# Splitting the power of the middle norms, turning rows before the rows of norms, and moving an addition to GpSimd

**Profile.** The page is one execution under the profiler, slowest core; times in us unless marked ns, Lnnn a source line. Parts: engine busy times, 40 slices in busy tenths (PEclk is TensorE's granted clock), DMA queues, the critical chain, the costliest instruction groups (busy, mean ns, idle before and its releaser), DMA issues.

```text
span 222.5 us, 3891 instructions; the slowest of 8 cores (218.6 to 222.5 us)
## 1 busy us (share of the span) xinstructions
PE 202.0 (91%) x1497; PEld 131.9 (59%) x1497; DVE 113.3 (51%) x311; ACT 92.5 (42%) x166; POOL 37.0 (17%) x99
## 2 busy tenths in 40 slices
PE   3995799999959999999999889798999999998994
PEld 1642357633434556699799448464574556654994
DVE  5259479598976324332720425739488621136200
ACT  3040767000125699555455173203721237512551
POOL 8760004220104354202000200130000000020000
PEclk9999999999995899999999999678888568888888
DMA  2687000000000000000000000000000000000000
GB/s 60 126 238 233 0 3 0 3 0 0 0 0 3 0 3 1 3 0 4 0 0 0 3 0 0 3 0 0 0 1 3 0 0 3 4 0 0 0 3 24
DMA packets 4026, 4.02 MB, mean 18 GB/s; under 512 B 1828, under 2 KB 3496, under 8 KB 3752
## 3 DMA queue, kind: packets, MB, share of 16 engines
q1 hardware_dynamic: 4008, 3.77, 6.4%
HBM read 3.64 MB, written 0.13 MB: 17 GB/s over the span
## 4 chain that ended last, share of the span: by engine, by line
PE 69%; DVE 18%; ACT 5%; issue 3%; DMA 1%; POOL 1%; DVEq 0%; ACTq 0%
PE score L1179 10%; PE work L951 8%; PE work L1079 5%; DVE row_max L1381 5%; PE score L1144 5%; PE score L1107 5%; PE score L1117 5%; PE work L857 3%; PE work L885 2%; PE work L866 2%; PE work L848 2%; PE score L1079 2%; PE work L858 2%; PE work L859 2%; PE work L834 2%
## 5 line engine op out<-in xcount | busy, mean ns | idle before, releaser
L726 ACT ACTIVATE pT<-score 128x768 f32<-128x768 f32 (+2 forms) x40 | 30.9, 849 | 43.4 <-PE score L1144 34.6
L1381 DVE TENSOR_REDUCE row_max<-score 128x2 f32<-128x512 f32 (+3 forms) x48 | 39.1, 863 | 15.1 <-PE score L1117 11.0
L1079 PE MATMUL work<-mask_q,ident_b 128*128 128x512 bf16 x101 | 31.1, 448 | 2.9 <-DVE rope_b_k L1360 1.9
L1179 PE MATMUL score<-w,hid 128*128 128x128 f32 x192 | 31.6, 290 | 0.1
L1179 PEld LDWEIGHTS score<-w,hid 128*128 128x128 f32 x192 | 26.7, 201 | 0.8 <-ACT hid L815 0.5
L815 ACT ACTIVATE hid<-work,b 128x256 f32<-128x256 f32 x38 | 18.0, 474 | 17.5 <-PE work L859 17.4
L621 POOL TENSOR_SCALAR_AFFINE_SELECT pT<-pT 128x256 f32<-128x256 f32 x32 | 12.3, 412 | 53.3 <-ACT pT L726 53.3
L1079 PEld LDWEIGHTS work<-mask_q,ident_b 128*128 128x128 bf16 x101 | 11.1, 116 | 14.9 <-issue 6.3
L951 PE MATMUL work<-pT,v 128*32 128x256 f32 (+3 forms) x320 | 19.0, 375 | 0.1
L1144 PE MATMUL score<-qs,ks 32*128 32x256 f32 (+3 forms) x160 | 16.3, 332 | 0.7 <-DVE row_max L1381 0.5
L1107 PE MATMUL score<-ks,qs 32*128 32x256 f32 (+3 forms) x96 | 16.8, 432 | 0.0
(11 more groups left out here) (249 smaller groups left out, 312.9 us busy)
## 6 DMA issues: line engine op xcount, KB each, us to landing
hid<-in_W1T SPq DMA_DIRECT2D x1, 1024.0 KB
w<-in_W2T SPq DMA_DIRECT2D x1, 1024.0 KB, 10.3
x_rows<-in_x SPq DMA_DIRECT2D x1, 256.0 KB, 2.9
cos<-in_cos SPq DMA_DIRECT2D x1, 256.0 KB, 4.0
sin<-in_sin SPq DMA_DIRECT2D x1, 256.0 KB, 4.0
own_cos<-in_own_cos SPq DMA_DIRECT2D x1, 128.0 KB, 9.8
own_sin<-in_own_sin SPq DMA_DIRECT2D x1, 128.0 KB, 9.8
pick_own<-in_pick_own SPq DMA_DIRECT2D x1, 128.0 KB, 8.7
```

Of the source, the lines that this page charges most:

```text
L726: nc.scalar.activation(dst, src, ACT.Exp, scale=SCALE).then_inc(sc_free[i].sem, 1)
L1079: pe.matmul(bank[:, :], ident_b[:, :], mask_q[:, :], start=True, stop=True)
L1179: last = pe.matmul(accum_y[:, t * P:(t + 1) * P], hid[:, c % 4, t * P:(t + 1) * P], w2[:, c, :], start=False, stop=(c == NCH - 1 and t == ...
L1381: ins = V_.tensor_reduce(row_max[:, item, qt, 2 * at:2 * at + 2], SC[i][:, :, to:to + keys_seen(item, qt)], AX.X, ALU.max)
```

**Timings so far.**

| | before |
|---|---|
| median of 3 runs | 226.05 us (224.73 to 226.9) |
| the profiled execution's own time | 224.28 us |
| span of its slowest core (core 1) | 222.5 us |
| spans of the eight cores | 218.6 to 222.5 us |
| mean granted TensorE clock of the cores | 0.898 to 0.914 |
| busy: TensorE, VectorE, ScalarE, GpSimd | 91%, 51%, 42%, 17% |

**Task.**

```python
x = x + 0.5 * ffn(_layernorm(x))
y = _layernorm(x)                       # "the middle norms"
norms = norm(y, axis=-1)
sim = (y @ y.T) / maximum(norms[:, :, None] * norms[:, None, :], 1e-8)
x = x + (softmax(sim) @ y + y)
x = x + 0.5 * ffn(_layernorm(x))
```

**Change tried.** The power of the middle stage becomes two powers of four columns, the first asked for as soon as its own input is there. In the list of events the normalisation and T_U now stand ahead of RROW, and 14 filler products stand before T_U where 15 stood before RROW. GpSimd adds mid_u to x in one operation, and VectorE adds the divided attention to that sum in place, so its own addition to x and the buffer between are gone.

```diff
--- before.py
+++ after.py
@@ -123,7 +123,7 @@
 
 
 
-MID = ("mid_moments", "rnorm", "mid_norm", "RROW", "T_U", "pairs", "DOTS0", "DOTS1", ("esim", 0), "DOTS2",
+MID = ("mid_moments", "mid_norm", "T_U", "rnorm", "RROW", "pairs", "DOTS0", "DOTS1", ("esim", 0), "DOTS2",
        ("esim", 1), "DOTS3", ("esim", 2), ("esim", 3), "AV0", "AV1")
 FRONT = ("T_X", "moments", "LATENT", "zn", "T_Z", "K", ("split_k", 0))
 QUERY = (("norm", "T_N", "Q", ("split_q", 0), "u"), ("norm", "T_OWN", "Q", ("split_q", 0), "u", "ROWS"))
@@ -239,7 +239,7 @@
 WARM = {
     ('work', 'CENTER', 0): 2, ('work', 'LATENT', 0): 2, ('work', 'T_Z', 0): 8, ('work', 'LATENT_W', 0): 4,
     ('work', 'V', 0): 4, ('work', 'PUT_Q0', 0): 9, ('max', 3, 1): 3, ('max', 6, 1): 5,
-    ('work', 'T_MAX2', 0): 21, ('work', 'HIDDEN0', 1): 4, ('work', 'RROW', 1): 15, ('work', 'DOTS0', 1): 4,
+    ('work', 'T_MAX2', 0): 21, ('work', 'HIDDEN0', 1): 4, ('work', 'T_U', 1): 14, ('work', 'DOTS0', 1): 4,
     ('work', 'LATENT', 1): 3, ('work', 'T_OWN', 1): 9, ('work', 'Q', 1): 5, ('work', 'K', 1): 4,
     ('work', 'PUT_K0', 1): 9, ('max', 0, 2): 1, ('work', 'T_OUT1', 2): 3, ('work', 'T_O', 2): 3,
     ('work', 'WO', 2): 1, ('work', 'T_X2', 2): 2, ('work', 'LOGIT', 2): 2, ('work', 'T_OH', 2): 4,
@@ -396,7 +396,7 @@
         latent_loads = sem("latent_loads")
         wdkv_scaled = sem("wdkv_scaled")
 
-        x_made = signal("x_made")
+        x_base = signal("x_base")
         late_loads = sem("late_loads")
         w2_loaded = sem("w2_loaded")
         zero_ready = sem("zero_ready")
@@ -600,10 +600,11 @@
                         ins = pool.tensor_copy(to, from_row[:, pair])
                 ins.then_inc(gather_ready, 1)
 
-            def power(item, asked, given, k, dst, src, cols):
+            def power(item, asked, given, k, dst, src, cols, first=0):
 
                 pool.wait_ge(*asked.at(item, k))
-                pool.tensor_tensor(dst[:, 0:cols], src[:, 0:cols], half_pow[:, 0:cols], ALU.pow).then_inc(given.sem, 1)
+                at = slice(first, first + cols)
+                pool.tensor_tensor(dst[:, at], src[:, at], half_pow[:, at], ALU.pow).then_inc(given.sem, 1)
 
             def input_power(item, given, cols):
 
@@ -622,6 +623,12 @@
                                              pattern=[[0, tile.shape[1]], [1, P]], channel_multiplier=-1)
                 ins.then_inc(causal.sem, 1)
 
+            def add_normed():
+
+                for made in mid_u_made:
+                    pool.wait_ge(*made.at(0, NT // 2))
+                pool.tensor_tensor(x[:, :, :], x[:, :, :], mid_u[:, :, 0:D], ALU.add).then_inc(x_base.sem, 1)
+
             def base(item):
 
                 now = rows_in(item)
@@ -633,7 +640,10 @@
                 elif what == "score" and causal_part(item, k % PER_GROUP[item] // GROUP):
                     future_keys(item, k)
                 elif what == "mid_moments":
-                    power(0, mid_pow_in, mid_pow_out, 1, factor_mid, powin, 2 * NT)
+                    power(0, mid_pow_in, mid_pow_out, 1, factor_mid, powin, NT)
+                    power(0, mid_pow_in, mid_pow_out, 2, factor_mid, powin, NT, first=NT)
+                elif what == "mid_norm":
+                    add_normed()
                 elif what == "moments":
                     input_power(item, pow_out, slice(NT, 2 * NT))
                     if item == 0:
@@ -980,7 +990,7 @@
                     if item == 0:
                         pe.wait_ge(x_loaded, 16)
                         return transposes(lambda t: x[:, t, :])
-                    return turned_as_made(lambda t: x[:, t, :], [(t, x_made.at(0, t // 2 + 1)) for t in range(NT)])
+                    return turned_as_made(lambda t: x[:, t, :], [(t, read_out(item, f"AV{t // 2}")) for t in range(NT)])
                 if name == "CENTER":
                     pe.wait_ge(wdkv_scaled, 1)
                     return product(centering[:, :], wdkv[:, :])
@@ -1499,8 +1509,9 @@
             def mid_moments(item):
 
                 moments()
-                then(V_.tensor_scalar(powin[:, 0:NT], mv[:, :, 1], LN_EPS, None, ALU.add))
-
+                V_.tensor_scalar(powin[:, 0:NT], mv[:, :, 1], LN_EPS, None, ALU.add).then_inc(mid_pow_in.sem, 1)
+
+                dve.wait_ge(*mid_pow_in.at(0, 1))
                 then(V_.reciprocal(mid_recip[:, :], powin[:, 0:NT]))
                 V_.scalar_tensor_tensor(out=powin[:, NT:2 * NT], in0=mv[:, :, 1], scalar=float(D), in1=mid_recip[:, :],
                                         op0=ALU.mult, op1=ALU.mult).then_inc(mid_pow_in.sem, 1)
@@ -1515,7 +1526,7 @@
 
             def reciprocal_norm(item):
 
-                dve.wait_ge(*mid_pow_out.at(0, 1))
+                dve.wait_ge(*mid_pow_out.at(0, 2))
                 V_.tensor_scalar(rnorm[:, :], factor_mid[:, NT:2 * NT], RECIP_CAP, None, ALU.min).then_inc(rnorm_ready.sem, 1)
 
             def similarity(item, t):
@@ -1530,18 +1541,16 @@
             def attended(item, a):
                 i = bank_of(item, f"AV{a}")
                 dve.wait_ge(*filled(item, f"AV{a}"))
+                dve.wait_ge(*x_base.at(0, 1))
                 bank = W[i][:, 0:2 * (D + 1)].rearrange("p (i c) -> p i c", i=2)
                 then(V_.reciprocal(recip_m[:, 2 * a:2 * a + 2], bank[:, :, D]))
                 for k in range(2):
                     t = 2 * a + k
-                    ins = V_.scalar_tensor_tensor(out=n[:, t, :], in0=bank[:, k, 0:D], scalar=recip_m[:, t:t + 1],
-                                                  in1=mid_u[:, t, 0:D], op0=ALU.mult, op1=ALU.add)
+                    ins = V_.scalar_tensor_tensor(out=x[:, t, :], in0=bank[:, k, 0:D], scalar=recip_m[:, t:t + 1],
+                                                  in1=x[:, t, :], op0=ALU.mult, op1=ALU.add)
                 ins.then_inc(w_free[i].sem, 1)
 
                 dve.wait_ge(*read_out(item, f"AV{a}"))
-                rows = slice(2 * a, 2 * a + 2)
-                V_.tensor_tensor(x[:, rows, :], x[:, rows, :], n[:, rows, :], ALU.add).then_inc(x_made.sem, 1)
-                dve.wait_ge(*x_made.at(0, a + 1))
                 row_stats(lambda t: x[:, t, :], range(2 * a, 2 * a + 2))
 
             def run(what, k, item):
```

**After the run.** Change in run time: -3.1%.

| | before | after |
|---|---|---|
| median | 225.39 us (4 runs, 222.63 to 226.90) | 217.53 us (4 runs, 216.36 to 219.82) |
| span of the slowest core, profiled execution | 222.5 us | 215.6 us |
| median span of the dies | 219.5 and 220.6 us | 210.2 and 212.1 us |
| mean granted clock of the cores | 0.898 to 0.914 | 0.943 to 0.983 |
| PE busy | 202.0 us | 192.3 us |

The ratio is 0.9691, with a 95% interval of 0.9615 to 0.9768: 3.1% faster, where 0.55% was forecast. This ratio, and those of the experiments, leave out slow executions (one die over 1% longer than the other at a lower clock, or a time over 1.5% above the kernel's fastest), and so they need not be the ratio of the medians.

What follows compares the result with a forecast made beforehand. Between the items a chain of dependences through all engines was taken to bound the kernel, not TensorE. Gains of 0.8 us (start) and 0.45 us (end), 1.25 of 226.05 us, gave 224.8 us, range 222.9 to 226.4.

Steps and rivals of the forecast that it cites:

- a danger: From about 138 us: fewer pauses bring the lower clock earlier or longer, ending at 227.2 us; slower by over 1%: 0.09.
- the gain of 1.25 us: Middle stage, both ends: shorter chain takes 1.25 us off 226.05, which gives 224.8 us.
- The start of the stage: Between the items: first half of the power starts T_U, its copy and DOTS0 earlier; gain 0.8 us.
- The first factors, T_U and its copy: Start of middle stage: factors at about 126.45, not 127.47; T_U ends near 127.85, its copy near 128.5, not 130.68.
- DOTS0 was put 0.3 us too late: Start of middle stage: rows of norms until 129.05, four fillers until about 129.9, where DOTS0 starts instead of at 130.73.
- The end of the stage: Between AV1 and T_X: the separate addition to x, 0.42 us plus 0.03 us hand-over, leaves the path; gain 0.45 us.
- GpSimd's 512 columns: GpSimd's added sum in the middle stage: perhaps 1.5 us, ending near 129.3, seven microseconds ahead of its use.

Runs made afterwards that it cites:

- The kernels that were to test the length by itself: Whole change with 20 fillers before T_U in place of 14: ratio 0.981; whole change with 9 fillers ahead of DOTS0 in place of 4: 215.49 us, ratio 0.985.

**Why the prediction was wrong, and what made the kernel 3% faster.**

**The main cause: TensorE's granted clock no longer fell to 0.81.** In the kernel before, all eight cores went from a granted clock of 1.00 to 0.81 near 137 us, during AV0 and AV1, and kept 0.81 to the end, but for stretches at 0.50. After the change no core did. The level of 0.81 lies between the full clock of 2.4 GHz and the halved one of 1.2 GHz (0.50), which shows elsewhere. From the copy of xT (the turned x of the second item) to the end core 0 took 78.2 us before (140.49 to 218.65) and 71.5 us after (138.21 to 209.68), 6.7 us for the same work. That it is the clock shows within one execution, of the kernel before with more fillers in both pauses of the stage: cores 0 and 1, which fell, took 78.3 and 78.2 us for this work, cores 3, 5 and 6, which didn't, 71.4 to 71.5 us, and the other three, which had a stretch at 0.50, 72.8 to 73.0 us. The 6.7 us are several times what the shorter chain gave. Of the halves of the change, the earlier T_U with the power in two parts, alone, gave 215.31 us beside 224.68, and no core of 32 fell; GpSimd's addition alone gave 222.04 us, and 28 of 32 cores were below 0.93.

**The step that failed: the clock was left out of the sum and named only as a danger.** The prediction said that it couldn't fix the clock, added nothing for it to the gain of 1.25 us, as if its low level were the same for both kernels, and let it enter only the range, on the slow side: a stage with fewer pauses would get the low clock earlier or for longer, ending at 227.2 us. The runs showed the opposite. The new stage kept 1.00, worth 6.7 us on core 0, and when the new kernel was given 8 fillers before T_U in place of 14, with a 1.7 us pause, 20 of 32 cores were below 0.93 again and the time was 222.16 us. The page before had the hint: PEclk went from 9 to between 5 and 8, right at the part to be changed, and 85 us of nearly full TensorE stood behind it. The prediction read this as a clock between 0.6 and 0.8, but the slices are means: core 1 ran at 0.81, with two stretches at 0.50. The Trainium skill, TensorE: Matmul & The Clock Gate, Part 1, describes a peak-current limiter that takes a whole die to 13/16 of the clock (81.2%) when three of its cores run dense matmuls, and holds it while the load lasts. The traces agree on the level (0.81) and on its holding; they differ on the die, as in two profiled executions of the kernel before with more fillers cores 0 and 1 fell, while cores 2 and 3 of the same die, and 4 to 7 of the other, stayed at 1.00 at that moment and never had 0.81.

**The start of the stage: right in mechanism, too small.** The prediction had the first half of the power start T_U, its copy and so DOTS0, the first product of the rows with each other, earlier by 0.83 us. DOTS0 came 5.88 us behind the last sum of item 0 (VectorE's last addition into x before the stage), not 7.02: 1.14 us. The first factors, T_U and its copy came within 0.1 us of the forecast; DOTS0 was put 0.3 us too late, since the spans of small products overlap: RROW started at 127.70, before T_U's last product ended at 127.86, and its eight products span 1.13 us, but the fillers behind them started after 0.97. Another 0.2 us came between DOTS0 and AV0 (3.63 us, not 3.83): DOTS1 had waited until ScalarE had read the rows of norms out of its bank, and the new order gave it T_U's bank, free earlier. With the clock at 1.00 in both, the new start alone took 15.53 us from the last sum to the copy of xT, where the old start took 16.88: 1.35 us. (No core of the kernel before kept 1.00 in its profile; the 16.88 is of it with more fillers in its pauses, on cores that did not fall, with DOTS0 at the same 7.02 us.)

**The end of the stage: right.** The forecast was 0.45 us for taking VectorE's addition to x out of the path from AV1 to T_X. With the clock at 1.00 in both, GpSimd's addition alone took the same stretch from 16.88 to 16.40 us: 0.48 us. GpSimd's 512 columns took 1.17 us (1.5 forecast) and ended about 7 us before VectorE used them.

**The sum at one clock.** From 16.88 to 15.05 us: 1.83 us, against 1.25 forecast. On core 0 the whole is 0.1 us ahead of the stage, 1.83 us of shorter chain, 0.3 us of the stage that had run at 0.81, and 6.7 us behind it: 8.9 us, where 9.0 were measured (218.65 to 209.68). The slowest core, which sets the time, gained less, since it also carries stretches at 0.50: before, core 1 took 3.3 us more than core 0 behind the stage; after, core 6 came to the stage 4.6 us later than core 0 and took 1.4 us more behind it. So the spans of the profiled executions moved 6.8 us (222.46 to 215.65), and the medians over all executions 7.86 us.

**What brings the fall is settled only in part.** A pause of TensorE isn't needed: with both pauses of the old kernel closed by fillers, TensorE was busy for 11.97 of the 12 us from 124 to 136 on a core that fell at 137.3, and 29 of 48 cores were below 0.93. It isn't without weight: closing the first pause brought 45 of 56 down to 20 of 48, though closing the second alone left 38 of 40. The order of T_U and RROW doesn't protect by itself either, as the new order with 8 fillers fell. What goes with the fall in all the profiled executions on chips that have it is lateness. In every pair that fell (cores 0 and 1, 2 and 3, and so on fell together), at least one core began AV0 10.85 us or more behind the last sum of item 0; in the nine pairs that began it after 9.5 us on both cores, none fell. Lateness isn't enough: seven pairs that began it at 10.85 us did not fall. With the first pause or both closed, the only pairs that fell were those whose cores began AV0 within 0.5 us of each other, each counted from its own start. Both are correlations, and the late cores of the new kernel with 8 fillers had been at 0.50 before. The kernels that were to test the length by itself ran on a chip where the kernel before kept its clock too, so which property of the new start keeps the clock up (its length, or how its light fillers and dense products follow each other) stays open.

**Not every chip falls.** On one of the three chips of the experiments the kernel before took 218.74 us, not 224.68 or 228.58, and only 5 of its 56 cores were below 0.93. There the new kernel with 20 fillers before T_U took 0.981 (0.977 to 0.986) of its time, so the change is also worth something where there is no fall; its 4 us there (214.2 beside 218.4 us) are more than the shorter chain's, and the runs don't show where they come from.

**What to carry to other kernels.**

Look at the granted clock of every core, slice by slice, before summing durations: where it steps down for the rest of a program, a change just ahead of the step can be worth more by moving the clock than by its own path, and as nothing here told the direction beforehand, a range must be wide on both sides. When a timing differs by several times the chain's gain, compare the same stretch of unchanged work in both traces; if it scaled and the granted clock differs there, as here (78.2 against 71.5 us at 0.81 and 1.00), the clock is the cause. Read such effects on more than one core, several executions and, where there is one, a second chip.

**What the runs showed of the hardware that was not expected.**

- The granted clock fell to 0.81 by pairs of cores (in 16 pairs of six profiled executions), 0.2 us apart on the two, each counted from its own start, and did not come back to 1.00 before the end of the program. In the kernel before, 45 and 47 of 56 cores had a mean clock below 0.93 on two chips, and 5 of 56 on a third.
- 45 us of dense products of the experts and scores, from about 80 to 124 us, ran at 1.00 without a fall on the same cores that fell 13 us later, in a stage with light fillers in it.
- A 1.7 us pause of TensorE ahead of T_U was followed by some 3 us at 0.50 on five of eight cores; the pause of 0.8 us of the kernel before was not, on any of its eight cores.
- One execution ran on all cores at 0.56 from its first 12 us to the end, with short stretches at 0.50, in 287.5 us.
